# Banded attention: score groups ahead of the maximum products in four of a unit's steps

### What is the reference?

```python
qkv = x @ w_in.T + b_in
scores = jnp.einsum('bqhd,bkhd->bhqk', q, k) / jnp.sqrt(d)          # 8 heads of 8
band = jnp.abs(idx[:, None] - idx[None, :]) <= local_size           # 64
scores = jnp.where(band[None, None], scores, neg)
attn = jax.nn.softmax(scores, axis=-1)
o = jnp.einsum('bhqk,bkhd->bqhd', attn, v).reshape(n, t, e)
o = o @ w_out.T + b_out
```

### What was edited?

In the steps n = 0 to 3 of a unit, PE's program has the score group first and the two maximum products behind it. With it, the waits for `mrow` and for the values come ahead of the wait for `got`. The operations, their number, buffers and the other engines' programs are the same.

```diff
@@ -1233,16 +1233,16 @@
                     if n == 7 and b == 0 and not first:
                         pe.wait_ge(v_s, i + 2 if has_tile(t, k, 1) else TILES)
                         out_project(i - 1)
+                    if n < SUB:
+                        if n == 0:
+                            pe.wait_ge(mrow[b], 16 * 3 * (i + 1))
+                            pe.wait_ge(v_s, i + 1)
+                        score(u, b, p, n)
                     if n <= 3 and has_next_unit(t, k):
                         if n == 0 and b == 1:
                             pe.wait_ge(got[1 - p], 96 * (t + p + 1))
                         for m in range(2 * n, 2 * n + 2):
                             maximum(u + 1, 1 - b, p if b == 0 else 1 - p, m)
-                    if n < SUB:
-                        if n == 0:
-                            pe.wait_ge(mrow[b], 16 * 3 * (i + 1))
-                            pe.wait_ge(v_s, i + 1)
-                        score(u, b, p, n)
                     if n == 9 and b == 1 and has_tile(t, k, 2):
                         project_v(i + 2)
                     if n >= 3 and n % 2 == 1:
```

### What does the profiler show before the change?

One profiled execution on the slowest core, in us unless ns is written; L12 is line 12 of the kernel. 1 busy time (PEld: TensorE's weight loads), 2 busy tenths in 40 slices (PEclk: granted clock), 3 DMA queues, 4 the chain that ended last, 5 costly groups with the idle time before them and its releaser, 6 DMA issues. The chain is left out here.

```text
span 1999.1 us, 50613 instructions
## 1 busy us (share of the span) xinstructions
PE 1538.6 (77%) x17941; PEld 1034.0 (52%) x17941; DVE 1142.2 (57%) x2718; ACT 862.6 (43%) x1913; POOL 426.7 (21%) x646
## 2 busy tenths in 40 slices
PE   4899899898999837888788889888888855604662
PEld 3677777777777724444444444444444433403552
DVE  4877686776878524455445445445545436895331
ACT  4666555555566312444444444444444432301110
POOL 1222111121112011221121221112122100003773
PEclk9999999999999967999999899899999985556776
DMA  4000000000000011222221212221122223104775
GB/s 132 2 3 3 3 2 3 3 3 3 2 2 3 3 51 46 65 62 69 69 69 56 59 59 69 69 69 59 59 65 60 70 100 109 56 3 99 160 163 123
DMA packets 81776, 105.29 MB, mean 53 GB/s; under 512 B 14320, under 2 KB 75024, under 8 KB 76816
## 3 DMA queue, kind: packets, MB, share of 16 engines
q1 hardware_dynamic: 73936, 92.75, 15.4%
q0 software_dynamic: 7680, 10.33, 3.3%
HBM read 75.45 MB, written 31.00 MB: 53 GB/s over the span
## 5 line engine op out<-in xcount | busy, mean ns | idle before, releaser
L1288 ACT ACTIVATE b_PT<-b_bS 128x384 f32<-128x384 f32 x512 | 245.9, 488 | 381.3 <-PE b_bS L1179 380.3
L1390 DVE TENSOR_REDUCE b_nm<-b_bM 128x2 f32<-128x384 f32 x512 | 261.9, 551 | 94.3 <-PE b_bM L1156 82.2
L1151 PE MATMUL b_bM<-b_band,b_identb 128*128 128x384 bf16 x512 | 177.7, 347 | 74.1 <-DMA b_QS<-b_scratch 42.4
L1398 DVE COPY b_Os<-b_bO 128x512 f32<-128x512 f32 x64 | 44.2, 691 | 310.6 <-PE b_bO L1192 310.6
L1174 PE MATMUL b_bS<-b_band,b_identb 128*128 128x384 bf16 x512 | 176.3, 344 | 6.5 <-DMA b_QS<-b_MT 5.0
L1156 PE MATMUL b_bM<-b_KS,b_QS 72*128 72x192 bf16 x1024 | 176.6, 255 | 0.0
L1179 PE MATMUL b_bS<-b_QS,b_KS 128*128 128x192 bf16 x1024 | 174.9, 254 | 0.0
L650 DVE SCALAR_TENSOR_TENSOR a_y<-a_zp,a_cw,a_y 128x256 f32<-128x256 f32 x336 | 143.0, 485 | 32.9 <-ACT a_zp L451 31.7
L1192 PE MATMUL b_bO<-b_PT,b_VA 128*32 128x192 f32 x2048 | 148.1, 364 | 5.2 <-ACT b_PT L1288 0.5
L319 PE MATMUL a_L<-a_Ti,a_AL 64*64 64x64 f32 x3072 | 114.9, 229 | 44.3 <-ACT a_oq L525 28.0
L1156 PEld LDWEIGHTS b_bM<-b_KS,b_QS 72*128 72x128 bf16 x1024 | 104.7, 102 | 63.0 <-issue 28.9
(11 more groups left out here) (208 smaller groups left out, 3097.2 us busy)
## 6 DMA issues: line engine op xcount, KB each, us to landing
b_KS<-b_scratch SPq DMA_DIRECT2D x96, 192.0 KB
b_QS<-b_scratch SPq DMA_DIRECT2D x96, 192.0 KB
b_scratch<-b_parts SPq DMA_DIRECT2D x64, 192.0 KB, 2.3
e_wgu<-in_w_gu SPq DMA_DIRECT2D x48, 192.0 KB, 3.3
e_rows<-e_hw SPq DMA_DIRECT2D x32, 152.0 KB, 1.8
e_wdn<-in_w_dn SPq DMA_DIRECT2D x48, 96.0 KB, 3.6
b_ctx<-in_ctx SPq DMA_DIRECT2D x32, 128.0 KB, 2.0
e_acc<-x_residual SPq DMA_DIRECT2D x2, 2048.0 KB, 11.8
```

What stands on the lines that cost most here:

```text
L1151: nc.tensor.matmul(o[:, 0:2 * SPAN].rearrange("p (h k) -> p h k", h=2), identb[:, :], band[:, qt:qt + 1, :].to_broadcast([P, 2, SPAN]), st ...
L1288: nc.scalar.activation(PT[n % 4][:, :, :].rearrange("p h t -> p (h t)"), bS[n % 2][:, 0:2 * SPAN], ACT.Exp).then_inc(exp_s, 1)
L1390: nc.vector.tensor_reduce(nm[:, qt, 2 * hp:2 * hp + 2], bM[n % 2][:, 0:2 * SPAN].rearrange("p (h k) -> p h k", h=2), AX.X, ALU.max, negate ...
```

### What were the times without the change?

| | |
|---|---|
| Time, median of 3 runs (range) | 1995.68 us (1990.48 to 1995.77) |
| Time of the profiled execution, its span | 2001.02 us, 1999.1 us |
| PE, PE weight load busy | 77%, 52% |
| DVE, ACT, GpSimd busy | 57%, 43%, 21% |
| Maximum products L1151, L1156: busy | 177.7 us, 176.6 us |
| Score products L1174, L1179: busy | 176.3 us, 174.9 us |
| Reduction of the maxima, L1390: busy, one | 261.9 us, 551 ns |
| Exponentials, L1288: busy, one | 245.9 us, 488 ns |

### Did it help?

Slower: a run takes 0.81% more time than it did.

The changed kernel takes 2009.15 us (median of 6 runs, 2006.49 to 2018.44), the kernel before 1995.72 us in the same comparison (6 runs, 1990.48 to 1997.52). The ratio is 1.0081, 95% interval 1.0054 to 1.0107: slower by 0.8%, some 13 to 16 us.

The account below looks back on a forecast made before the run. No engine is full; loops of waits bound the attention. A gain of 0.4 less a loss of 0.1 us a tile, times 32 tiles, takes about 10 us off 1995.7: 1986 us, range 1966 to 2007 us.

Parts of the forecast that it names:

- Slack of the reductions with b = 1: Reductions end 2.1 us before GpSimd's subtraction does; starting up to 1 us later, they stay inside that slack.
- Gain of the scores with b = 1: One pair of maximum products (0.67 us) leaves the path ahead of each score; 0.4 us a tile gained on average.
- Units with b = 0: Reductions have no slack; the first starts 0.2 us later behind score 0, about 0.1 us a tile lost.
- The sum: Over 32 tiles, 0.4 - 0.1 = 0.3 us a tile gained, about 10 us in all.
- the other side: Split 0.7 us later with b = 0, rows landing last with b = 1 giving nothing back: 22 us, 2018 us.

### Why was the prediction wrong?

**What happened.** The main cause of the slowdown is a collision between two engines that have nothing to wait for from each other. A tile has two units, b = 0 and b = 1. In those with b = 1 the change puts the maximum products behind score 0, which waits for the DMAs of the maximum rows, so they start 0.72 us later. DVE's last reduction then ends 0.65 us later, and the multiply into `b_On` (L1403) that DVE's program has behind it slides with it. It now starts together with GpSimd's second subtraction (L1458), which takes 1.68 us in place of 1.16 in each of these units; the split of the maxima, which is on the path, waits behind it. With the change in the units with b = 1 alone the kernel took 1.0065 times the time before, with the change in b = 0 alone 1.0009. With PE's order untouched and only the multiply moved onto the subtraction it took 1.0075. With the multiply held in the changed kernel until the split was done the subtraction was back at 1.16 us, but the kernel took 1.0128, as PE's clock now fell to half behind the wait for the rows in 13 of 29 tiles. With ten idle-filling products on PE ahead of that wait, which keep the clock up, it took 1.0022 with the multiply held and 1.0093 without: the place of the multiply is worth 0.7%.

**Slack of the reductions with b = 1 (the step that failed).** The prediction read 2.1 us between the last reduction and the end of GpSimd's subtraction, and let the reductions come up to 1 us later inside it. They came 0.65 us later, and as a dependence the slack was there: the split never waited for them. But DVE's program goes on behind them. The multiply, which nobody waits for at that point, ended 0.24 us ahead of the subtraction in the kernel before (1330.56 and 1330.80), and this, not 2.1 us, was the real margin: the multiply came 0.58 us later and the subtraction 0.34 us earlier. The 0.52 us that the collision costs are larger than the 0.34 us that the scores gave. The kernel before already showed the signature in its units with b = 0, unread: there GpSimd's first cast took 0.7 us under the multiply (in place of 0.20).

```profile
1317.31 0.69 DVE L1403 TENSOR_TENSOR b_On<-b_Os,b_rDn 128x512 f32<-128x512 f32 x1 [0.20 <-ACT b_rDn L1296]
...
1317.35 0.71 POOL L1467 CAST b_NP<-b_nm 128x16 bf16<-128x16 f32 x1 [10.28 <-DVE b_nm L1390]
```

The Trainium skill, "SBUF — State Buffer", section "Who interferes with whom", says that a VectorE instruction with two SBUF inputs contends with a GpSimd instruction that reads SBUF, and that whoever issues first makes the other wait in full. `b_Os` and `b_rDn` are two such inputs. By that rule, the trace agrees in who waits: started 0.01 us behind the multiply the subtraction stretched, started 0.12 us ahead of it (the multiply moved, PE's order as before) the multiply did, to 1.59 us. The size is a little less than in full: 0.52 us more under a multiply of 0.68.

**Gain of the scores with b = 1 (0.4 us a tile).** The prediction expected score 0 to start earlier because a pair of products no longer stood ahead of it. In the changed kernel the cast and the subtraction did start 0.33 and 0.34 us earlier. But that the size came out near is luck, for the reason was another: with the change in b = 1 alone they moved by 0.02 us, and not forward. Score 0 starts 17.14 us behind the previous tile's last copy before, and 17.09 with b = 1 alone, where PE stands idle for 1.16 us until the rows have landed; the pair of products of 0.67 us that stood ahead of it had been free, done while the rows were on their way. PE's wait for the rows between 900 and 1600 us, 3.2 us in the weight loads of the kernel before, became 43.4 us. With the full change score 0 starts at 16.85 us, so most of the 0.33 us is there before it: the rows land 3.62 us behind the copy with b = 0, against 3.76 with b = 1 alone, and that copy itself ends 0.10 us earlier. Why is not settled; it appears only with the units of b = 0 changed as well.

**Units with b = 0 (0.1 us a tile lost).** The size was right: ACT's copy of the maxima into `b_MT` ends at 13.23 in place of 13.19 us, and the ratio of this part alone is 1.0009. The mechanism was in part luck. The last reduction ended 0.29 us later, more than was counted, and 0.25 us of it came back because GpSimd's first cast stood less under DVE's multiply (0.44 in place of 0.69 us).

**The sum and the other side.** 0.4 - 0.1 = 0.3 us gained a tile became 0.21 us lost in the profiled executions, +0.34 - 0.52 and some 0.03 us behind them. 32 x 0.21 = 6.7 us is less than the 13 us between the medians. Some 5.6 us of the rest are scatter: the profiled execution of the kernel before was 5.3 us slower than its median, that of the changed kernel 0.3 us faster. What is left, about 1 us, is open; it can be the place where PE's lower clock falls, which no run isolated for the changed kernel as it is. The way to the slower side that the prediction named had the rows land last with b = 1, which they do, and a split 0.7 us later with b = 0; that one came 0.29 us later and cost 0.04 us further on. That its 2018 us lie nearer to the 2009 us measured is no support for it.

### What carries over to other kernels?

Slack isn't read off from the one dependence: when an engine's work slides later, all that its program has behind it slides too, and DVE work with two SBUF inputs, as the multiply here, must be looked for beside GpSimd work that is on the path, within the slide. Products that fill a wait for DMAs were free here, and putting the waiting product ahead of them moves the wait into the open. Mending one stall may lengthen a wait of PE elsewhere and cost its clock; look at the durations of like products after each edit.

### What did the runs show of the hardware?

- Two elementwise instructions on DVE and GpSimd, 128x512 f32 each, don't slow each other evenly. The one that started earlier, by 0.01 to 0.12 us, keeps its time, the other stretches: 1.16 to 1.68 us for the subtraction, 0.69 to 1.59 us for the multiply, and a cast of 128x16 elements goes from 0.20 to 0.66 us behind it.
- With the multiply held, PE waited 1.59 us ahead of score 0 in one tile and went on at full clock, and 1.76 us in the next and went on at a granted clock of 0.51 (products of 128x384 at 0.33 and 0.53 us). Over 29 tiles, waits of 0.9 to 2.1 us stood ahead of the full clock in 16 and waits of 1.6 to 3.2 us ahead of the lower one in 13 (the two ranges overlap). The lower clock goes with 11.28 - 9.48 = 1.8 us more a tile behind the first maximum product; with ten added products of PE ahead of the wait none of the 29 tiles had it there.
